# A two-layer feed-forward kernel: first stage and last pairs of sums put in another order

**Trace summary.** How to read it: one execution, slowest core, us unless ns; L and a number is a source line. 1 busy time by engine, 2 the same in 40 slices (tenths; PEclk the granted TensorE clock), 3 DMA queues, 4 the chain that set the end, 5 groups by cost and what they waited for, 6 DMA issues and landing times. The chain is left out here.

```text
span 763.7 us, 9568 instructions
## 1 busy us (share of the span) xinstructions
PE 740.0 (97%) x3248; PEld 609.5 (80%) x3248; DVE 554.5 (73%) x725; ACT 420.4 (55%) x727; POOL 78.3 (10%) x68
## 2 busy tenths in 40 slices
PE   6599999999999999999999999999999999999997
PEld 5478888878878878888888888888888888888876
DVE  6598866776976487767776877767776877757585
ACT  3866175574754175666647265666656363626531
POOL 0063524333430000000000000000000000000000
PEclk9899999999999999999999999999999999999999
DMA  8957978988628696655516798766515696665552
GB/s 325 308 185 218 292 214 264 288 262 250 221 99 290 210 383 230 220 194 193 180 56 229 254 385 265 222 202 192 180 56 183 229 382 220 199 192 194 193 165 111
DMA packets 92160, 170.60 MB, mean 223 GB/s; under 512 B 8528, under 2 KB 25040, under 8 KB 91472
## 3 DMA queue, kind: packets, MB, share of 16 engines
q1 hardware_dynamic: 91824, 169.90, 67.4%
q10 hardware_dynamic: 288, 0.08, 0.0%
HBM read 130.10 MB, written 40.89 MB: 224 GB/s over the span
## 5 line engine op out<-in xcount | busy, mean ns | idle before, releaser
L1138 PE MATMUL ps<-x_hi,ring 128*128 128x512 f32 x672 | 262.1, 390 | 3.0 <-DVE x_lo L932 1.8
L1139 PE MATMUL ps<-x_lo,ring 128*128 128x512 f32 x672 | 261.5, 389 | 0.0
L1140 PE MATMUL ps<-x_hi,ring 128*128 128x512 f32 x672 | 261.4, 389 | 0.0
L1138 PEld LDWEIGHTS ps<-x_hi,ring 128*128 128x128 f32 x672 | 126.1, 188 | 31.4 <-DVE x_lo L932 2.7
L1140 PEld LDWEIGHTS ps<-x_hi,ring 128*128 128x128 f32 x672 | 126.1, 188 | 26.3
L1139 PEld LDWEIGHTS ps<-x_lo,ring 128*128 128x128 f32 x672 | 126.1, 188 | 26.1
L388 ACT ACTIVATE xt<-xt,gated,gate_n 128x64 f32<-128x64 f32 x216 | 74.6, 430 | 37.2 <-DVE gated L741 37.2
L497 ACT ACTIVATE f<-ps,bias 128x512 f32<-128x512 f32 x96 | 64.8, 690 | 42.2 <-PE ps L1140 42.2
L932 DVE TENSOR_TENSOR x_lo<-x_sum,x_hi 128x512 fp32r<-128x512 f32 x96 | 76.8, 818 | 4.2 <-ACT x_hi L535 3.4
L853 DVE TENSOR_TENSOR ps<-s,ps 128x512 f32<-128x512 f32 x48 | 33.3, 693 | 51.1 <-PE ps L1140 50.7
L890 DVE TENSOR_TENSOR res<-ps,res 128x512 f32<-128x512 f32 x72 | 48.3, 687 | 23.6 <-PE ps L1140 23.2
(11 more groups left out here) (80 smaller groups left out, 1002.0 us busy)
## 6 DMA issues: line engine op xcount, KB each, us to landing
ring<-made_w SPq DMA_DIRECT2D x336, 256.0 KB, 3.7
made_w<-made SPq DMA_DIRECT2D x16, 1280.0 KB, 6.0
xt<-in_x SPq DMA_DIRECT2D x32, 256.0 KB, 5.6
code<-in_codes SPq DMA_DIRECT2D x16, 512.0 KB, 8.3
scale<-made_s SPq DMA_DIRECT2D x16, 512.0 KB, 8.0
res<-in_x SPq DMA_DIRECT2D x4, 2048.0 KB, 10.1
made_w<-plain SPq DMA_DIRECT2D x64, 128.0 KB, 6.3
out<-res SPq DMA_DIRECT2D x12, 512.0 KB, 5.5
```

The costliest lines, as they stand in the source:

```text
L1138: pe.matmul(dest, w_hi, a_hi, start=start, stop=False, skip_group_check=True)
L1139: pe.matmul(dest, w_hi, a_lo, start=False, stop=False, skip_group_check=True)
L1140: return pe.matmul(dest, w_lo, a_hi, start=False, stop=stop, skip_group_check=True)
```

**Old kernel.**

| what | before |
|---|---|
| time, median of 3 runs | 765.02 us (764.61 to 765.81) |
| profiled execution: its time | 765.55 us |
| profiled execution: its span | 763.7 us |
| TensorE busy | 740.0 us (97% of the span) |
| VectorE busy | 554.5 us (73%) |
| ScalarE busy | 420.4 us (55%) |
| GpSimd busy | 78.3 us (10%) |
| DMA, mean over the span | 223 GB/s |
| granted TensorE clock, mean | 0.993 |

**Computes.**

```python
def cond(v, q, W3, b3, W2, b2):                      # v = x: 64 x 64 x 512, q: 64 x 256
    q_emb = relu(q @ W3 + b3)
    x = (n * v + sum(v, axis=1)) * q_emb[:, None, :]  # n = 64
    return relu(x @ W2 + b2)

def ffn(x1, ...):                                    # hidden size 2048
    w_up = dequant4bit(w_up_q, w_up_scale).T         # (q - 7.5) * scale of its block of 64
    x2 = relu(x1 @ w_up + b_up + x1 @ w_up_lora_a @ w_up_lora_b)
    w_down = dequant4bit(w_down_q, w_down_scale).T
    return x2 @ w_down + b_down + x2 @ w_down_lora_a @ w_down_lora_b

out = x + ffn(cond(x, cond_1024, W3, b3, W2, b2))
```

**Change tried.** In the first stage the loads are issued in another order, and W2's and the biases by ScalarE's queue instead of SyncE's. W3 comes by tiles, the first alone. Of the scales two units are copied first, the rest later; the tables shrink from 128 to 96 partitions and come in two parts. ScalarE instead of VectorE modulates tile 1, VectorE instead of ScalarE tile 6, and tile 7 is summed before tile 6. For the tiles k = 0 to 2 of the first half, TensorE goes pass by pass over four banks, each pass with a wait of its own. Two low parts of x1 are made before the weights of unit 1 are dequantized. In the last superblock the sums of the last two pairs of x2 are made step by step for both pairs at once, in the order in which TensorE takes them. At the very end c11 is copied to SBUF and added by VectorE to the output, and M6 is multiplied before M7.

```diff
-    ON_DVE, ON_ACT = (0, 1, 2, 3, 5), (4, 6, 7)
+    ON_DVE, ON_ACT, SUMMED = (0, 2, 3, 5, 6), (1, 4, 7), (0, 1, 2, 3, 4, 5, 7, 6)
+
+    def sum_no(s, t):
+        return SUMMED.index(t) + 1 if s == 0 else 8 * s + t + 1
 
...
+            def copy_scales(units, copied):
+                n = units.stop - units.start
+                sp.dma_start(made_s[units], scales[units].unsqueeze(2).to_broadcast([n, 2, COPIES, 1024])).then_inc(copied, 16)
+
...
-            sp.dma_start(raw_w3[:], w3[:]).then_inc(cond_loaded, 16)
-            for k in range(KD):
-                load_x(0, k)
-                sp.dma_start(raw_w2[:, k, :], w2[:, k, :]).then_inc(w2_raw[k], 16)
-                if k == 1:
-                    sp.dma_start(made_s, scales.unsqueeze(2).to_broadcast([UNITS, 2, COPIES, 1024])).then_inc(scales_copied, 16)
-            sp.dma_start(raw_tables[:], tables[:]).then_inc(tables_loaded, 16)
-            load_x(0, KD)
-            load_x(0, KD + 1)
+            sp.dma_start(raw_w3[:, 0], w3[:, 0]).then_inc(cond_loaded, 16)
+            load_x(0, 0)
+            sp.dma_start(raw_w3[:, 1:KD], w3[:, 1:KD]).then_inc(w3_loaded, 16)
+            for t in range(1, 5):
+                load_x(0, t)
+            copy_scales(slice(0, 2), first_scales_copied)
+            sp.dma_start(raw_tables[0:THREE, 0:2 * D + T], tables[:, 0:2 * D + T]).then_inc(tables_loaded, 16)
+            load_x(0, 5)
+            load_x(0, 7)
             load_codes(0)
+            load_x(0, 6)
+            sp.wait_ge(first_scales_copied, 16)
+            load_scale(0)
+            load_codes(1)
+            load_scale(1)
+            copy_scales(slice(2, UNITS), scales_copied)
+            sp.dma_start(raw_tables[0:THREE, 2 * D + T:], tables[:, 2 * D + T:]).then_inc(rest_loaded, 16)
+            load_codes(2)
             sp.wait_ge(scales_copied, 16)
-            load_scale(0)
-            load_x(0, KD + 2)
-            load_x(0, KD + 3)
-            for u in (1, 2):
-                load_codes(u)
-                load_scale(u)
+            load_scale(2)
             sp.wait_ge(w2_split, KD)
             for k in range(KD):
                 sp.dma_start(made_w2[k], w2_in_ring[k][:].rearrange("p h v -> p (h v)").bitcast(F32)).then_inc(w2_stored, 16)
...
-                for t, (a, j) in enumerate(((1, 0), (0, 1), (0, 0), (1, 1))):
+                for t, (a, j) in enumerate(((1, 0), (0, 1)) + (((1, 1), (0, 0)) if dd else ((0, 0), (1, 1)))):
                     sp.wait_ge(res_done, 4 * down_no(s, 3, dd) + t + 1)
                     sp.dma_start(out[s, :, dd + 2 * a, j * T:(j + 1) * T], res[:, dd + 2 * a, j, :]).then_inc(out_stored, 16)
             sp.wait_ge(out_stored, 64 * (SBS - 1) + 128)
...
             act.dma_start(raw_cond[:], cond[:]).then_inc(cond_loaded, 16)
-            act.dma_start(bias[:, 0:biases.shape[1]], biases[:]).then_inc(bias_loaded, 16)
+            for k in range(KD):
+                act.dma_start(raw_w2[:, k, :], w2[:, k, :]).then_inc(w2_raw[k], 16)
+                if k == 0:
+                    act.dma_start(bias[:, 0:biases.shape[1]], biases[:]).then_inc(bias_loaded, 16)
             act.wait_ge(bias_loaded, 16)
             act.activation(b_spare, b3[:, 0:1], ACT.Relu).then_inc(bias_done, 1)
-            w2_high(0)
-            for k in range(KD):
+
+            def gate_tile(k):
                 act.wait_ge(gate_ready, k + 1)
                 act.activation(gate[:, k, :], ps[4 + k][:, 0:BATCH], ACT.Relu, bias=b3[:, k:k + 1]).then_inc(gate_done, 1)
+
+            gate_tile(0)
+            w2_high(0)
             x_high(0, 0)
-            w2_high(1)
+            for k in range(1, KD):
+                gate_tile(k)
             act.wait_ge(gate_done, KD)
             act.mul(gate_n[:], gate[:], float(SEQ)).then_inc(gate_done, 1)
+            w2_high(1)
+            x_modulate(0, 1)
             x_high(0, 1)
             w2_high(2)
             x_high(0, 2)
             w2_high(3)
             x_high(0, 3)
-            act.wait_ge(tables_loaded, 16)
-            act.copy(lora[:].rearrange("p v d -> p (v d)"), raw_tables[:, 0:2 * D]).then_inc(tab_cast, 1)
-            act.copy(wide_flat[:, 0:T], raw_wide[:, 0:T]).then_inc(tab_cast, 1)
             x_modulate(0, 4)
             x_high(0, 4)
-            x_modulate(0, 6)
+            act.wait_ge(tables_loaded, 16)
+            act.copy(lora_flat, raw_lora).then_inc(tab_cast, 1)
             z_tile(0, 0, 0, 0)
             z_tile(0, 0, 1, 1)
-            x1p_high(0, 0)
             x_high(0, 5)
+            act.copy(wide_flat[:, 0:T], raw_wide[:, 0:T]).then_inc(tab_cast, 1)
+            x_modulate(0, 7)
+            x_high(0, 6)
             z_tile(0, 0, 2, 2)
             z_tile(0, 0, 3, 3)
+            x_high(0, 7)
+            x1p_high(0, 0)
             x1p_high(0, 2)
-            x_high(0, 6)
-            x_modulate(0, 7)
-            x_high(0, 7)
-            act.copy(wide_flat[:, T:], raw_wide[:, T:]).then_inc(tab_cast, 1)
             plain_high(0)
             for m in range(KD):
                 z_tile(0, 1, m, (4 + m) % RING6)
                 if m % 2:
                     x1p_high(1, m - 1)
+            act.wait_ge(rest_loaded, 16)
+            act.copy(wide_flat[:, T:], raw_wide[:, T:]).then_inc(tab_cast, 1)
...
@@ -630,10 +653,10 @@
                         for step in (1, 2, 3):
                             x2_high(s, (n - 1) // 2, step)
                     if n == 13 and last:
-                        x2_high(s, 6, 3)
+                        x2_high(s, 6, 2)
+                        x2_high(s, 7, 2)
+                    if n == 14 and last:
                         x2_high(s, 6, 4)
-                    if n == 14 and last:
-                        x2_high(s, 7, 3)
                         x2_high(s, 7, 4)
...
-                    if n == 12 and last:
-                        x2_high(s, 6, 2)
-                    if n == 13 and last:
-                        x2_high(s, 7, 2)
                     if not last and n in (8, 10):
                         x_high(s + 1, {8: 0, 10: 2}[n])
                         x_high(s + 1, {8: 1, 10: 3}[n])
                     before = (s, n)
-            pass_c11(*before)
+
+            act.wait_ge(prod[M1], chain_no(SBS - 1, LAST[-1]) + 1)
+            act.copy(s4[:], ps[4 * (before[1] % 2) + BP][:]).then_inc(q_down_done, 1)
...
             x_sum(0, 0)
             x_shift(0)
             x_modulate(0)
+            x_sum(0, 1)
             w2_low(0)
-            x_sum(0, 1)
-            x_shift(1)
             x_low(0, 0)
-            x_modulate(1)
-            w2_low(1)
+            x_gate(0, 1)
             x_sum(0, 2)
             x_shift(2)
-            x_low(0, 1)
             x_modulate(2)
-            w2_low(2)
+            w2_low(1)
             x_sum(0, 3)
             x_shift(3)
+            x_low(0, 1)
+            x_modulate(3)
+            w2_low(2)
             x_low(0, 2)
-            x_modulate(3)
-            w2_low(3)
             x_sum(0, 4)
             x_gate(0, 4)
+            w2_low(3)
             x_low(0, 3)
-            lora_low()
-            wide_low(slice(0, T), 2)
             x_sum(0, 5)
             x_shift(5)
             x_modulate(5)
-            x_sum(0, 6)
-            x_gate(0, 6)
+            x_low(0, 4)
             x_sum(0, 7)
             x_gate(0, 7)
+            lora_low()
+            x_low(0, 5)
+            x_sum(0, 6)
+            x_shift(6)
+            x_modulate(6)
+            wide_low(slice(0, T), 2)
+            x_low(0, 6)
             dequantize(0)
-            x_low(0, 4)
+            x_low(0, 7)
             add_lora(0)
-            x_low(0, 5)
             x1p_low(0, 0)
             x1p_low(0, 2)
-            x_low(0, 6)
+            plain_low(0)
             dequantize(1)
-            x_low(0, 7)
-            plain_low(0)
             dve.wait_ge(bias_loaded, 16)
             dve.scalar_tensor_tensor(out=b_c22, in0=b_down[:, 2:4], scalar=2.0, in1=b_down[:, 0:2], op0=ALU.mult,
                                      op1=ALU.subtract).then_inc(bias_done, 1)
-            wide_low(slice(T, NH * P), 3)
             add_lora(1)
             x1p_low(1, 0)
             x1p_low(1, 2)
+            wide_low(slice(T, NH * P), 3)
 
...
                     if n in (6, 10) or n == 14 and not last:
                         x2_low(s, n // 2 - 1, 4)
                     if n == 13 and last:
+                        x2_total(s, 6, 2)
+                        x2_total(s, 7, 2)
                         x2_low(s, 6, 1)
-                        x2_low(s, 6, 2)
                     if n == 14 and last:
-                        x2_low(s, 7, 1)
+                        x2_low(s, 6, 3)
+                        x2_low(s, 7, 3)
                     if unit[0] != "W":
                         share(s, n)
                     if was[0] == "D" and was[1] == 3:
@@ -1066,15 +1091,13 @@
                             x2_low(s, (n - 1) // 2, step)
                     if n == 12 and last:
```

(99 more changed lines are left out.)

**Predicted.** The prediction took TensorE's waits for operands at the start as the bound, with VectorE and ScalarE setting the pace there after the change. Sum: 765.0 - 11.4 (start, net) - 1.6 (end) = 752.0 us, range 748.5 to 757.0.

**After the run.** Change in run time: -1.7%.

| what | before | after |
|---|---|---|
| time, median | 764.86 us (764.61 to 765.81, 4 runs) | 751.87 us (750.74 to 752.93, 4 runs) |
| ratio after/before | | 0.9828, 95% interval 0.981 to 0.9846 |
| profiled execution: its time | 765.55 us | 750.74 us |
| profiled execution: its span | 763.7 us | 748.8 us |
| TensorE busy | 740.0 us | 734.6 us (98% of the span) |

The change makes the kernel 13.0 us faster by the medians and 14.8 us by the two profiled executions (14.9 by their spans); the profiled one of after is the fastest of its four.

The account below looks back on a forecast made before the run.

Parts of the forecast that it names:

- The start is bound by operands, and the late tiles of x hang on transfers meant for later: First stage: TensorE waits 2.32 and 5.88 us for operands; tile 6 is summed only at 26.98 us, behind a DMA.
- The clock returns: First stage, 30.8 to 36 us: TensorE had 0.50 of its clock, so 5.2 us gave about 2.6 us of full-speed work.
- The first product of x near 8.5 us: TensorE's start on x: the first pass needs only xm_hi and W2's high half, so 8.5 us instead of 10.90.
- The last tile of x near 18 us: First-stage loads: codes, most scales and much of the tables move behind x; last tile lands near 18 us, not 28.
- VectorE sets the pace after that, to 36.7 us, and 1.3 us for a stall at a lower clock: Before the plain products: VectorE and ScalarE set the pace to about 36.7 us; with 1.3 us allowed, start near 38.0.
- 0.3 us for VectorE's backlog in the first units: Units after the start: VectorE's backlog of about 5 us costs 0.3 us, leaving net 11.4 us.
- The end, 1.6 of 2.5 us: Kernel's end: reordered sums and copying c11 while M6 runs return 1.6 of 2.5 us of exposed TensorE stalls.
- the gain of the start: First stage: plain products begin near 38.0 us instead of 49.66, 11.7 us earlier.

**Why the prediction was right in its sum, and which steps missed.**

The prediction was 752.0 us (13.0 us less); 751.87 us was measured, and 751.57 in a second comparison. The main cause of the gain is the start: the plain products of superblock 0 begin at 37.43 us instead of 49.66, because the operands now arrive in the order of use and the engines prepare them in that order; 10.9 us of these 12.2 remain at superblock 1. The rest comes from the end, where the last superblock's change alone, put into the old kernel, measured 3.4 us.

- **The start is bound by operands, and the late tiles of x hang on transfers meant for later: right, and part of the cause.** With only the transfers put back into the changed kernel, the plain products start at 43.63 us and the time is 757.16 us. With only the engines' order put back, they start at 45.62 us and the time is 759.78. So, against 49.66 us before, the new transfers alone win 4.0 us at this point, the new order alone 6.0, and both 12.2; at superblock 1 it is 4.3, 4.1 and 10.9 us in the same traces. Before, SyncE waited 3.6 us for the copy of the scales and only then issued tiles 6 and 7. But TensorE's wait of 5.88 us was for tile 4's low part, the part of the tile that VectorE subtracts out, and the new transfers alone brought that only from 30.11 to 28.43 us. The prediction gave the order of instructions no share of its own, though it counted on it for VectorE's pace. In the old order tile 4's low part stands behind three later tiles, so its early arrival is of no use; with the old transfers VectorE waits 2.52, 2.43 and 2.49 us for tiles 2, 4 and 7.
- **The clock returns: right.** Before, the granted clock was 0.50 of 2.4 GHz from 30.8 to 36 us, after TensorE had waited 5.88 us. The changed kernel has no such gap, and its granted clock is 1.00 in every window read. (Its first products of x are still spaced 0.44 us where later ones take 0.23, and the kernel before has 0.43 there, both in windows with a granted clock of 1.00; this part of the start is the same in both.) With the old order and the new transfers, gaps of 2.76 and 1.81 us were followed by 0.66 from 35 to 40 us; with the old transfers and the new order, a gap of 1.76 us right before the plain products was followed by 0.61 until 48 us. In the changed kernel the gap there is 1.50 us and the clock stays at 1.00; it also stayed, behind a gap of 1.79 us, with 2.83 us of extra work on VectorE. So the length of this one gap doesn't decide it.
- **The first product of x near 8.5 us: wrong, it starts at 10.66.** The mistake was to take the gate as ready when its first W3 tile was. The biases, now second in ScalarE's queue, landed for use at 8.29 us, and the other three W3 tiles, behind tile 0 of x, at 8.08, with twelve products of the gate ahead of x in TensorE's list. The Trainium skill, "DMA: Bandwidth & Descriptors", section "Queues, rings and completion order", says that each DMA engine takes turns between the queues that have work for it. The traces agree: behind all of W3 in SyncE's queue, tile 0 of x was read at 5.41 us in the kernel before, and at 8.79 us where W2 was in ScalarE's queue at the same time. That second kernel had the rest of W3 moved ahead of tile 0 and the biases ahead of W2; W3 landed at 4.80 us, and the kernel took 753.03 us against 751.57.
- **The last tile of x near 18 us: it landed at 21.3**, 13.1 us after its issue at 8.17. It cost nothing, since VectorE came to it only at 25.76 us.
- **VectorE sets the pace after that, to 36.7 us, and 1.3 us for a stall at a lower clock: the place right, the reason of the allowance wrong.** The start came at 37.43 where 38.0 was forecast. No lower clock was granted there; the time went at the head of VectorE's chain, 1.53 us of waiting for the gate. That VectorE has no slack is shown: 2.83 us of extra work in its list moved the plain products by 2.83 us, and superblock 1 by 3.1.
- **0.3 us for VectorE's backlog in the first units: too small, 1.4 us.** The lead falls from 12.23 to 10.86 us. TensorE waits 0.69 us for x1's second low parts at 44.37 us, the largest of these losses. VectorE is slower there: of two low parts of 128x1024 in a row, the first, begun at 32.26 us, takes 1.22 us and the second 2.31, and GpSimd adds weights from 32.42 us on. VectorE's making of plain's low part takes 1.75 us at 35.63, beside GpSimd, and 1.23 at 57.48, with GpSimd idle. The Trainium skill, "SBUF — State Buffer", section "SBUF: two separate sides", calls the port pair that the two engines share an exclusive lock. The longer times agree with blocking: the slow low part ends at 35.71 us, 1.1 us after GpSimd's first addition (32.42 to 34.62). But no run here took GpSimd away.
- **The end, 1.6 of 2.5 us: the worst-sized term, it measured 3.4.** The waits that the profile prints (1.36, 0.48 and 0.66 us, 2.5 together) are shorter than what they cost. Products in a row start every 0.23 us but are printed with 0.39 us, so each printed gap leaves out 0.16; and behind the first product after a gap the next one starts after 0.35 instead of 0.23 us. An estimate by these spacings is 2.5 + 3 x 0.28 = 3.3 us. From one copy of M4 to the next the same units took 11.18 and 10.33 us before and 9.52 us after. And the new order gave all of it back, not two thirds.

The misses partly cancel: the gain of the start was put 0.5 us too small, the loss in the first units 1.1 too small, and the gain of the end 1.8 too small. By the traces the sum is 10.9 + 3.4 = 14.3 us; the two timed comparisons gave 13.0 and 14.7, with the kernel before at 764.86 and 766.31 us. That the first agrees with 13.0 to a tenth is partly luck.

**What to carry to other kernels.**

An operand loaded early is worth nothing until the lists of the engines that prepare it are in the same order, and a reordered list waits for operands that still land late: change both, and look for the one engine that has no idle time left between the first operand and the first steady product. Size a stall by the spacing of the same instruction in a stretch with it and one without it, not by the idle time printed. When a load is moved up, write down which load of the same stretch moves back.

**What the runs showed of the hardware.**

- Loads issued by ScalarE delay those issued by SyncE: tile 0 of x, behind 512 KB of W3 in SyncE's queue, was read at 5.41 us when ScalarE had issued 78 KB, and at 8.79 us when it issued 1 MB of W2 as well. Within a queue the place counts: the 14 KB of biases took 4.4 us from issue to landing as ScalarE's second load before and 6.6 us behind 256 KB of W2; 384 KB of W3 took 6.4 us behind tile 0 of x and 3.6 us ahead of it.
- VectorE was slower while GpSimd added weights: a low part of 128x1024 values took 1.23 us with GpSimd idle, and 1.75 and 2.31 us beside it.
- In superblock 1 the same ten units took 92.5 us in four of the eight traces and 92.8 to 93.1 us in the other four, whether the start was the old or the new one. The longest two have a gap of TensorE of 0.28 and 0.38 us for which the profile names no releaser; what causes it was not settled.
